# Head mixing beside the experts: two VectorE operations put into GpSimd's order

## The chip, the cores and the metric

One core of one Trainium2 chip. The time is device microseconds of one execution, here the median of three runs of the kernel. PE is TensorE, DVE is VectorE, ACT is ScalarE, POOL is GpSimd, SP is SyncE.

## What is computed

A network of four layers on 32 sequences of 141 tokens with 128 features (64 image patches and 77 text tokens), each step a layer norm, a block and a residual addition. Three of its steps matter here:

```python
# experts: h += sum over 8 experts of weight * (gelu(x @ w1[e]) @ w2[e]), the first 1024 tokens are routed
h = jax.nn.gelu(xg @ w1[e], approximate=False)
y = jnp.where((bin_ids == e)[:, None], h @ w2[e], y)
...
# attention of layer 1: of each token with itself, over its 8 heads of 16 features
attn = jnp.einsum('bwhd,bwgd->bwhg', q, k) * SCALE
attn = jax.nn.softmax(attn, axis=-1)
out = jnp.einsum('bwhg,bwgd->bwhd', attn, v)
...
out = out @ w_proj.T + b_proj
```

The attention of layer 1 mixes heads, not tokens, so a tile of 128 tokens is a piece of work of its own: 36 tiles in all. Tokens that no expert touches have their input ready before the experts run, so 27 of the 36 tiles are mixed beside the experts and the last 9 in the stage behind them.

## The kernel before

The program runs in stages, and between two stages all engines meet. Each engine has its own block of code per stage and its queue in exactly the order in which that block issues; semaphores hold an instruction, and everything queued behind it on its engine, until its inputs are there.

`HeadMixing` holds the steps of one tile `n`. TensorE projects q and k into PSUM (`project_qk`) and v (`project_v`); ScalarE copies q and k to SBUF (`leave_qk`). GpSimd multiplies all pairs of heads, 128x1024 elements (`products`, L990). VectorE sums them to 64 scores (`scores`, L1004), takes the maxima of the 8 rows (L1006) and subtracts them (L1010, tile `shifted`). ScalarE takes the exponential (`exponentials`, L974, tile `weight`). VectorE multiplies with v (`mix`, L1020), sums the weights (L1022) and the products (L1026) and inverts the sum (L1028); GpSimd scales (`scale`, L998), TensorE turns three tiles at once (`turn`, L959), and ScalarE writes them over the normed input (`leave_turned`, L979). Scores, maxima and products have 3 slots, shifted and weight tiles 6.

`experts_and_mixing` (from L1031) interleaves that with the experts. There are 16 steps `m`, one for each of 8 experts and two chunks of 512 tokens: four up-projections (`up`, L1076) into two PSUM banks, four gelus of them (`gelus`, L1121), four down-projections into one bank (`down`, L1085), and on VectorE `add_part`: the product with the tokens' shares (L1164, tile `part`), which sets the bank free, and its addition to `h` (L1167). Nine groups `g` of three tiles each hold two steps, the last two groups one:

- TensorE: `down` of the step before, `up`, `turn` of group g-1, two `project_qk`, `project_v`, then `down`, `up`, one `project_qk`.
- ScalarE: `gelus`, `leave_turned`, two `leave_qk`, `gelus`, one `leave_qk`, and the three exponentials of the next group; the first three exponentials stand ahead of the first gelus. Exponential and gelu need different tables, so each group loads two.
- GpSimd: four `products` ahead, then for each tile n the products of n+4 and the scaling of n.
- VectorE: the scores run three tiles ahead of the mix, with a part behind the first mix of a group and behind the third scores.

`mixing_and_projection` (from L1190) does the last 9 tiles in three groups and multiplies finished tiles with the output weights (`project`, L1229); VectorE adds each of its 8 results to `h` (`add`, L1298), and TensorE waits for that before the next. Its `products`, `scores` and `scale` come from the same class, and on VectorE the fourth scores precede the first mix.

The lines that set these orders are the loops in the engines' blocks:

```python
for n in range(4):
    mixing.products(pool, n)
for n in range(LAST):
    if n + 4 < LAST:
        mixing.products(pool, n + 4)
    mixing.scale(pool, n)
```

Of the kernel before, what the change touches and what calls it, by code (L numbers as in the profile page):

```python
# [18 lines left out]
ALU = mybir.AluOpType  # L19
# [3 lines left out]
P = 128  # L23
# [7 lines left out]
CHUNK = 512  # L31
# [873 lines left out]
class HeadMixing:  # L905
# [76 lines left out]
    def products(self, pool, n):  # L982
# [6 lines left out]
        wide = [P, self.HEADS, self.HEADS, self.HD]  # L989
        pool.tensor_tensor(self.prod[s][:], q.unsqueeze(2).broadcast_to(wide), k.unsqueeze(1).broadcast_to(wide), ALU.mult).then_inc(self.prod_made, 1)  # L990

    def scale(self, pool, n):
        s = n % self.SLOTS
        pool.wait_ge(self.mixed_made, n + 1)
        pool.wait_ge(self.inv_made, n + 1)
        if n >= self.WIDE:
            pool.wait_ge(self.turn_made, n // self.SLOTS - 1)
        pool.tensor_tensor(self.scaled[n % self.WIDE][:].rearrange("p (h d) -> p h d", d=self.HD), self.mixed[s][:],  # L998
                           self.inv[s][:].unsqueeze(2).broadcast_to([P, self.HEADS, self.HD]), ALU.mult).then_inc(self.scaled_made, 1)

    def scores(self, ve, n):
        s = n % self.SLOTS
        ve.wait_ge(self.prod_made, n + 1)
        ve.tensor_reduce(self.score[s][:], self.prod[s][:], AX.X, ALU.add).then_inc(self.score_made, 1)  # L1004
        ve.wait_ge(self.score_made, n + 1)
        ve.tensor_reduce(self.top[s][:], self.score[s][:], AX.X, ALU.max).then_inc(self.top_made, 1)  # L1006
        ve.wait_ge(self.top_made, n + 1)
        if n >= self.WIDE:
            ve.wait_ge(self.weight_made, n - self.WIDE + 1)
        ve.tensor_tensor(self.shifted[n % self.WIDE][:], self.score[s][:], self.top[s][:].unsqueeze(2).broadcast_to([P, self.HEADS, self.HEADS]),  # L1010
                         ALU.subtract).then_inc(self.shifted_made, 1)

    def mix(self, ve, n):
        s = n % self.SLOTS
# [16 lines left out]
def experts_and_mixing(nc, core, dram, share):  # L1031
# [9 lines left out]
    with ExitStack() as ctx:  # L1041
# [15 lines left out]
        with nc.Block() as block:  # L1057
            @block.sync
            def _(sp):
                for e in range(EXPERTS):  # L1060
                    if e >= 2:
                        sp.wait_ge(down_made, CHUNKS * (e - 1))
                    sp.dma_start(w1[e % 2][:], dram["m_w1"][e]).then_inc(w_in[e % 2], 16)
                    sp.dma_start(w2[e % 2][:], dram["m_w2"][e]).then_inc(w_in[e % 2], 16)

            @block.tensor
            def _(pe):
                def up(m):
                    e, c = m // CHUNKS, m % CHUNKS
                    if c == 0:  # L1070
                        pe.wait_ge(w_in[e % 2], 32 * (e // 2 + 1))
                    for f in range(FC):
                        k = FC * m + f
                        if k >= 2:
                            pe.wait_ge(gelu_made, k - 1)
                        pe.matmul(up_ps[k % 2][:], w1[e % 2][:, f * P:(f + 1) * P], core.normed[:, c * CHUNK:(c + 1) * CHUNK],  # L1076
                                  start=True, stop=True).then_inc(up_made, 1)

                def down(m):
                    e, c = m // CHUNKS, m % CHUNKS  # L1080
                    pe.wait_ge(gelu_made, FC * (m + 1))
                    if m:
                        pe.wait_ge(part_made, m)
                    for f in range(FC):
                        mm = pe.matmul(down_ps[:], w2[e % 2][:, f], hid[m % 2][:, f], start=(f == 0), stop=(f == FC - 1))  # L1085
                    mm.then_inc(down_made, 1)

                def project_qk(n):
                    if n < LAST:
                        mixing.project_qk(pe, n)  # L1090

                for n in range(5):
                    project_qk(n)
                mixing.project_v(pe, 0)
                for g in range(GROUPS):
                    steps = steps_of(g)
                    if g:
                        down(steps[0] - 1)
                    up(steps[0])
                    if g:  # L1100
                        mixing.turn(pe, g - 1)
                    project_qk(OF * g + 5)
                    project_qk(OF * g + 6)
                    if g + 1 < GROUPS:
                        mixing.project_v(pe, g + 1)
                    if len(steps) > 1:
                        down(steps[0])
                        up(steps[1])
                    project_qk(OF * g + 7)
                down(STEPS - 1)  # L1110
                mixing.turn(pe, GROUPS - 1)

            @block.scalar
            def _(act):
                def gelus(m):
                    if m >= 2:
                        act.wait_ge(down_made, m - 1)
                    for f in range(FC):
                        k = FC * m + f
                        act.wait_ge(up_made, k + 1)  # L1120
                        act.activation(hid[m % 2][:, f], up_ps[k % 2][:], ACT.Gelu).then_inc(gelu_made, 1)  # L1121

                def leave_qk(n):
                    if n < LAST:
                        mixing.leave_qk(act, n)

                for n in range(5):
                    leave_qk(n)
                for n in range(OF):
                    mixing.exponentials(act, n)  # L1130
                for g in range(GROUPS):
                    steps = steps_of(g)
                    gelus(steps[0])
                    if g:
                        mixing.leave_turned(act, g - 1)
                    leave_qk(OF * g + 5)
                    leave_qk(OF * g + 6)
                    if len(steps) > 1:
                        gelus(steps[1])
                    leave_qk(OF * g + 7)  # L1140
                    if g + 1 < GROUPS:
                        for j in range(OF):
                            mixing.exponentials(act, OF * (g + 1) + j)
                mixing.leave_turned(act, GROUPS - 1)

            @block.gpsimd
            def _(pool):
                for n in range(4):
                    mixing.products(pool, n)
                for n in range(LAST):  # L1150
                    if n + 4 < LAST:
                        mixing.products(pool, n + 4)
                    mixing.scale(pool, n)

            @block.vector
            def _(ve):
                def add_part(m):
                    e, c = m // CHUNKS, m % CHUNKS
                    if c == 0:
                        ve.wait_ge(core.share_in, 16 * (e + 1))  # L1160
                    if m >= 2:
                        ve.wait_ge(core.routed, m - 1)
                    ve.wait_ge(down_made, m + 1)
                    ve.tensor_tensor(part[c][:], down_ps[:], share[:, e, c * CHUNK:(c + 1) * CHUNK], ALU.mult).then_inc(part_made, 1)  # L1164
                    ve.wait_ge(part_made, m + 1)
                    h_c = core.h[:, c * CHUNK:(c + 1) * CHUNK]
                    ve.tensor_tensor(h_c, h_c, part[c][:], ALU.add).then_inc(core.routed, 1)  # L1167

                def scores(n):
                    if n < LAST:  # L1170
                        mixing.scores(ve, n)

                for n in range(OF):
                    scores(n)
                for g in range(GROUPS):
                    n, steps = OF * g, steps_of(g)
                    scores(n + 3)
                    mixing.mix(ve, n)
                    if g:
                        add_part(steps[0] - 1)  # L1180
                    scores(n + 4)
                    mixing.mix(ve, n + 1)
                    scores(n + 5)
                    if len(steps) > 1:
                        add_part(steps[0])
                    mixing.mix(ve, n + 2)
                add_part(STEPS - 1)


def mixing_and_projection(nc, core):  # L1190
# [11 lines left out]
    with ExitStack() as ctx:  # L1202
# [15 lines left out]
        with nc.Block() as block:  # L1218
# [55 lines left out]
            @block.gpsimd  # L1274
            def _(pool):
                for n in range(4):
                    mixing.products(pool, OF * GROUPS[0] + n)
                for n in range(OF * GROUPS[0], LAST):
                    if n + 4 < LAST:
                        mixing.products(pool, n + 4)  # L1280
                    mixing.scale(pool, n)
# [1073 lines left out]
```

## Time and profile before

| What | us |
|---|---|
| Median of 3 runs | 2287.45 (2287.28 to 2287.95) |
| Profiled execution | 2285.53 |
| its span | 2283.8 |
| TensorE, VectorE, ScalarE, GpSimd busy | 1647.3, 1665.4, 1344.0, 655.4 |
| Stage of experts and mixing | 380 to 542 |
| Stage of mixing and projection | 555 to 629 |

The page gives busy time over the whole run, and its stages have different limits; the stages of the table are about a tenth of the run together. In the rows below, times in a timeline count from the start of the span. A name such as `a_prod` stands for all buffers of that name, and for both `prod` and `prod2` of the class; `a1b` is the second stage's. What stands in brackets is how long the engine was idle just before, and what ended that.

### The profile page before, as it was taken

Reading aid. Unit: us, or ns where it says so; the run is one execution under the profiler, and the core shown is the slowest. Engines: PE = TensorE matmul, PEld = TensorE weight load, DVE = VectorE, ACT = ScalarE, POOL = GpSimd, SP = SyncE. Lnnn points to the kernel's source line nnn. Section 1 sums busy time; section 2 is a strip of 40 time slices with the busy share of each in tenths; the row PEclk is TensorE's granted clock in tenths of the full one; section 3 lists DMA queues with packets and bytes.
Section 4 is the critical chain, followed back from the end, with each engine's and each line's share of the span. In section 5 each row is a group of like instructions: output and inputs, shape, how many; then the busy total and the mean of one; then the engine's idle time right before and its main releaser. Section 6 shows DMA issues by size and latency. Waiting matters only on the chain. (4 is left out here: it accounts for less than half of the span.)

```text
span 2283.8 us, 43627 instructions
## 1 busy us (share of the span) xinstructions
PE 1647.3 (72%) x14668; PEld 1127.0 (49%) x14668; DVE 1665.4 (73%) x4251; ACT 1344.0 (59%) x3256; POOL 655.4 (29%) x1009
## 2 busy tenths in 40 slices
PE   3479995997645555655555798676666699999975
PEld 1278882443522222222223464465555478888843
DVE  3646666998779888988855555789999646566554
ACT  1138872443039999999963301179999456666630
POOL 1135553443200000000002222256666323333313
PEclk8689997997669999999987756889999789999985
DMA  5000002000000000000000000000000000000001
GB/s 146 1 8 15 15 10 93 28 28 1 1 5 1 1 1 1 1 1 1 1 1 0 0 0 0 1 10 10 10 9 10 1 1 1 1 2 1 1 1 41
DMA packets 28992, 26.40 MB, mean 12 GB/s; under 512 B 11170, under 2 KB 23120, under 8 KB 28672
## 3 DMA queue, kind: packets, MB, share of 16 engines
q1 hardware_dynamic: 27360, 22.26, 3.3%
q8 instruction: 106, 1.74, 0.3%
q0 software_dynamic: 864, 1.43, 0.3%
q14 instruction: 86, 0.70, 0.1%
q10 hardware_dynamic: 576, 0.26, 0.0%
HBM read 16.96 MB, written 2.34 MB: 8 GB/s over the span
## 5 line engine op out<-in xcount | busy, mean ns | idle before, releaser
L1395 PE MATMUL f_sum_ps<-f_value,f_cols 128*32 128x282 f32 x4096 | 271.2, 406 | 234.7 <-ACT f_value L1411 216.7
L1395 PEld LDWEIGHTS f_sum_ps<-f_value,f_cols 128*32 128x32 f32 x4096 | 121.6, 110 | 384.3 <-ACT f_value L1411 268.4
L1411 ACT ACTIVATE f_value<-f_sin_at 128x4512 f32<-128x4512 int16 x64 | 252.9, 3951 | 11.1 <-DVE f_sin_at L1450 11.1
L1411 ACT ACTIVATE f_value<-f_cos_at 128x4512 f32<-128x4512 int16 x64 | 252.9, 3951 | 0.0
L349 POOL TENSOR_TENSOR a_ln_sq<-a_ln_cent 128x282 f32<-128x282 f32 x26 | 17.1, 656 | 605.0 <-DVE a_ln_cent L368 605.0
L1442 DVE TENSOR_SCALAR f_angle<-normed,f_scale,f_shift 128x2256 int16<-128x2256 f32 x128 | 180.1, 1449 | 0.0
L777 PE MATMUL f_s_ps<-f_k_all,f_qbd 128*128 128x141 f32 x576 | 98.7, 311 | 96.0 <-ACT f_prob L854 86.6
L1893 POOL TENSOR_TENSOR a_prob<-a_prob,a_rinv 128x384 f32<-128x384 f32 x96 | 79.5, 828 | 247.8 <-DVE a_rinv L2062 247.8
L2015 ACT ACTIVATE a_prob<-a_s_ps,a_negmax 128x141 f32<-128x141 f32 x288 | 105.3, 375 | 76.0 <-DVE a_negmax L2050 73.8
L777 PEld LDWEIGHTS f_s_ps<-f_k_all,f_qbd 128*128 128x128 f32 x576 | 79.3, 200 | 118.8 <-ACT f_prob L854 70.1
L1450 DVE TENSOR_SCALAR f_sin_at<-f_angle 128x4512 int16<-128x4512 int16 x64 | 85.4, 1335 | 42.1 <-ACT f_value L1411 41.7
L762 POOL TENSOR_TENSOR f_prob<-f_prob,f_left 128x423 f32<-128x423 f32 x96 | 98.7, 1028 | 42.9 <-DVE f_left L881 28.1
L582 POOL TENSOR_TENSOR a_prob<-a_prob,a_rinv 128x423 f32<-128x423 f32 x96 | 85.2, 888 | 87.8 <-DVE a_rinv L667 87.6
L2070 DVE COPY a_pt_rest<-a_rest_ps 13x128 f32<-13x128 f32 x288 | 81.2, 282 | 40.0 <-PE a_rest_ps L1951 35.9
L652 ACT ACTIVATE a_prob<-a_s_ps,a_negmax 128x141 f32<-128x141 f32 x288 | 104.1, 375 | 0.4 <-DVE a_negmax L661 0.4
L826 ACT ACTIVATE f_pt<-f_pt_ps 71x384 f32<-71x384 f32 x192 | 93.1, 485 | 17.9 <-PE f_pt_ps L787 17.9
L602 PE MATMUL a_s_ps<-a_k_all,a_qbd 128*128 128x141 f32 x576 | 94.1, 303 | 13.1 <-DMA a_qbd<-a_q_all 11.7
L765 POOL TENSOR_TENSOR f_prob<-f_prob,f_rinv 128x423 f32<-128x423 f32 x96 | 85.2, 888 | 62.4 <-DVE f_rinv L888 62.2
L1933 PEld LDWEIGHTS a_s_ps<-normed,a_y 128*128 128x128 f32 x576 | 80.8, 192 | 35.4 <-issue 19.0
L854 ACT ACTIVATE f_prob<-f_s_ps,f_negmax 128x141 f32<-128x141 f32 x288 | 88.1, 377 | 13.4 <-ACT f_negmax L848 9.8
L602 PEld LDWEIGHTS a_s_ps<-a_k_all,a_qbd 128*128 128x128 f32 x576 | 78.6, 199 | 26.2 <-issue 26.0
L1933 PE MATMUL a_s_ps<-normed,a_y 128*128 128x141 f32 x576 | 89.2, 291 | 2.0 <-ACT a_prob L2015 2.0
(364 smaller groups left out, 4521.6 us busy)
## 6 DMA issues: line engine op xcount, KB each, us to landing
m_share<-expert_share SPq DMA_DIRECT2D x8, 512.0 KB, 6.9
m_w<-in_m_w SPq DMA_DIRECT2D x16, 256.0 KB, 2.8
f_qbd<-f_q_all SPq DMA_DIRECT2D x256, 8.8 KB, 1.8
a_qbd<-a_q_all SPq DMA_DIRECT2D x128, 17.6 KB, 1.9
out_h<-h SPq DMA_DIRECT2D x4, 564.0 KB, 4.3
tok_x<-in_x SPq DMA_DIRECT2D x4, 512.0 KB, 10.0
h<-in_txt POOLq DMA_DIRECT2D x1, 1232.0 KB, 12.0
w_f_we<-in_f_we SPq DMA_DIRECT2D x1, 1024.0 KB
```

The lines of the kernel that those rows point to most:

```text
L602: mm = pe.matmul(scores(d)[:, t], qbd[b // 2 % 2][:, b % 2, r0:r0 + P], k_all[:, b * SEQ:(b + 1) * SEQ], start=True, stop=True)
L652: a = act.activation(prob[d % 5][:, t, 0:SEQ], scores(d)[:, t], ACT.Exp, bias=negmax[d % 3][:, t:t + 1], accum_out=rsum[d % 3][:, t:t + 1])
L762: pool.tensor_tensor(pr, pr, left[m % 3][:], ALU.mult).then_inc(mask_made, 1)
L777: mm = pe.matmul(scores(d)[:, t], qbd[b % 2][:, r0:r0 + P], k_all[:, b * SEQ:(b + 1) * SEQ], start=True, stop=True)
L826: act.activation(pt[b % 2][:, f, g * GROUP:(g + 1) * GROUP], pt_ps[n % 3][0:HALF, 0:GROUP], ACT.Copy, scale=1.0 / FLAG).then_inc(pt_sb, 1)
L854: a = act.activation(prob[d % 4][:, t, 0:SEQ], scores(d)[:, t], ACT.Exp, bias=negmax[d % 3][:, t:t + 1])
L1395: mm = pe.matmul(sum_ps[j % 2][q][32 * p:32 * (p + 1), 0:N], cols[:, j, r, cs], value[a % 3][:, i, t0:t0 + N], start=(r == 0 and cs == 1), ...
L1411: act.activation(value[a % 3][:], at[k % 2][:], ACT.Sin, bias=-math.pi, scale=STEP).then_inc(value_made, 1)
L1442: ve.tensor_scalar(angle[:, i], core.normed[:, c * T:(c + 1) * T], scale[:, n:n + 1], shift[:, n:n + 1], ALU.mult, ALU.add).then_inc(angle ...
L1450: ve.tensor_scalar(sin_at[s][:], angle[:], LUT - 1, None, ALU.bitwise_and).then_inc(sin_at_made, 1)
L1933: mm = pe.matmul(scores(d)[:, t], y[b % 2][:, r0:r0 + P], x_of(b), start=True, stop=True)
L2015: a = act.activation(prob[d % 4][:, t], scores(d)[:, t], ACT.Exp, bias=negmax[d % 3][:, t:t + 1], accum_out=rsum[d % 3][:, t:t + 1])
```

## The change

The subtraction of the maxima leaves `scores` on VectorE for a new `shift` on GpSimd, in both stages. In the loop ahead of the groups it stands behind each of the first three products; after that `shift` of n+3 stands ahead of the products of n+4. The addition of a part to `h` leaves VectorE too: `weigh_part` keeps the product with the shares there, and GpSimd's `add_part` adds it, one group's first part behind the products of the second tile, the other at the group's end. The scores get a wait: their slot is free only when GpSimd has made the subtraction three tiles back. Nothing moves on TensorE, ScalarE or the DMA queues.

```diff
--- before.py
+++ after.py
@@ -989,6 +989,14 @@
         wide = [P, self.HEADS, self.HEADS, self.HD]
         pool.tensor_tensor(self.prod[s][:], q.unsqueeze(2).broadcast_to(wide), k.unsqueeze(1).broadcast_to(wide), ALU.mult).then_inc(self.prod_made, 1)
 
+    def shift(self, pool, n):
+        s = n % self.SLOTS
+        pool.wait_ge(self.top_made, n + 1)
+        if n >= self.WIDE:
+            pool.wait_ge(self.weight_made, n - self.WIDE + 1)
+        pool.tensor_tensor(self.shifted[n % self.WIDE][:], self.score[s][:], self.top[s][:].unsqueeze(2).broadcast_to([P, self.HEADS, self.HEADS]),
+                           ALU.subtract).then_inc(self.shifted_made, 1)
+
     def scale(self, pool, n):
         s = n % self.SLOTS
         pool.wait_ge(self.mixed_made, n + 1)
@@ -1001,14 +1009,11 @@
     def scores(self, ve, n):
         s = n % self.SLOTS
         ve.wait_ge(self.prod_made, n + 1)
+        if n >= self.SLOTS:
+            ve.wait_ge(self.shifted_made, n - 2)
         ve.tensor_reduce(self.score[s][:], self.prod[s][:], AX.X, ALU.add).then_inc(self.score_made, 1)
         ve.wait_ge(self.score_made, n + 1)
         ve.tensor_reduce(self.top[s][:], self.score[s][:], AX.X, ALU.max).then_inc(self.top_made, 1)
-        ve.wait_ge(self.top_made, n + 1)
-        if n >= self.WIDE:
-            ve.wait_ge(self.weight_made, n - self.WIDE + 1)
-        ve.tensor_tensor(self.shifted[n % self.WIDE][:], self.score[s][:], self.top[s][:].unsqueeze(2).broadcast_to([P, self.HEADS, self.HEADS]),
-                         ALU.subtract).then_inc(self.shifted_made, 1)
 
     def mix(self, ve, n):
         s = n % self.SLOTS
@@ -1145,16 +1150,34 @@
 
             @block.gpsimd
             def _(pool):
+                def add_part(m):
+                    c = m % CHUNKS
+                    pool.wait_ge(part_made, m + 1)
+                    h_c = core.h[:, c * CHUNK:(c + 1) * CHUNK]
+                    pool.tensor_tensor(h_c, h_c, part[c][:], ALU.add).then_inc(core.routed, 1)
+
                 for n in range(4):
                     mixing.products(pool, n)
-                for n in range(LAST):
-                    if n + 4 < LAST:
-                        mixing.products(pool, n + 4)
-                    mixing.scale(pool, n)
+                    if n < OF:
+                        mixing.shift(pool, n)
+                for g in range(GROUPS):
+                    steps = steps_of(g)
+                    for j in range(OF):
+                        n = OF * g + j
+                        if n + 3 < LAST:
+                            mixing.shift(pool, n + 3)
+                        if n + 4 < LAST:
+                            mixing.products(pool, n + 4)
+                        if j == 1 and g:
+                            add_part(steps[0] - 1)
+                        mixing.scale(pool, n)
+                    if len(steps) > 1:
+                        add_part(steps[0])
+                add_part(STEPS - 1)
 
             @block.vector
             def _(ve):
-                def add_part(m):
+                def weigh_part(m):
                     e, c = m // CHUNKS, m % CHUNKS
                     if c == 0:
                         ve.wait_ge(core.share_in, 16 * (e + 1))
@@ -1162,9 +1185,6 @@
                         ve.wait_ge(core.routed, m - 1)
                     ve.wait_ge(down_made, m + 1)
                     ve.tensor_tensor(part[c][:], down_ps[:], share[:, e, c * CHUNK:(c + 1) * CHUNK], ALU.mult).then_inc(part_made, 1)
-                    ve.wait_ge(part_made, m + 1)
-                    h_c = core.h[:, c * CHUNK:(c + 1) * CHUNK]
-                    ve.tensor_tensor(h_c, h_c, part[c][:], ALU.add).then_inc(core.routed, 1)
 
                 def scores(n):
                     if n < LAST:
@@ -1177,14 +1197,14 @@
                     scores(n + 3)
                     mixing.mix(ve, n)
                     if g:
-                        add_part(steps[0] - 1)
+                        weigh_part(steps[0] - 1)
                     scores(n + 4)
                     mixing.mix(ve, n + 1)
                     scores(n + 5)
                     if len(steps) > 1:
-                        add_part(steps[0])
+                        weigh_part(steps[0])
                     mixing.mix(ve, n + 2)
-                add_part(STEPS - 1)
+                weigh_part(STEPS - 1)
 
 
 def mixing_and_projection(nc, core):
@@ -1275,7 +1295,11 @@
             def _(pool):
                 for n in range(4):
                     mixing.products(pool, OF * GROUPS[0] + n)
+                    if n < OF:
+                        mixing.shift(pool, OF * GROUPS[0] + n)
                 for n in range(OF * GROUPS[0], LAST):
+                    if n + 3 < LAST:
+                        mixing.shift(pool, n + 3)
                     if n + 4 < LAST:
                         mixing.products(pool, n + 4)
                     mixing.scale(pool, n)
```

GpSimd's queue at the start of the stage of experts, before: five products, then scalings and products in turn (`a_prod` is the product of q and k).

```order
L1146 UNCONDITIONAL_BRANCH
L990 TENSOR_TENSOR a_prod<-a_qk 128x1024 x5
L998 TENSOR_TENSOR a_scaled<-a_mixed,a_inv 128x128
L990 TENSOR_TENSOR a_prod<-a_qk 128x1024
L998 TENSOR_TENSOR a_scaled<-a_mixed,a_inv 128x128
```

The same place in the changed kernel:

```order
L990 TENSOR_TENSOR a_prod<-a_qk 128x1024
L997 TENSOR_TENSOR a_shifted<-a_score,a_top 128x64
L990 TENSOR_TENSOR a_prod<-a_qk 128x1024
L997 TENSOR_TENSOR a_shifted<-a_score,a_top 128x64
L990 TENSOR_TENSOR a_prod<-a_qk 128x1024
L997 TENSOR_TENSOR a_shifted<-a_score,a_top 128x64
L990 TENSOR_TENSOR a_prod<-a_qk 128x1024
L997 TENSOR_TENSOR a_shifted<-a_score,a_top 128x64
L990 TENSOR_TENSOR a_prod<-a_qk 128x1024
L1006 TENSOR_TENSOR a_scaled<-a_mixed,a_inv 128x128
```

A subtraction, which reads what VectorE makes of the product ahead of it, now stands between every two products. The stage of mixing and projection begins in the same way.

GpSimd's queue at the end of the stage of experts, before:

```order
L998 TENSOR_TENSOR a_scaled<-a_mixed,a_inv 128x128
L990 TENSOR_TENSOR a_prod<-a_qk 128x1024
L998 TENSOR_TENSOR a_scaled<-a_mixed,a_inv 128x128
L990 TENSOR_TENSOR a_prod<-a_qk 128x1024
L998 TENSOR_TENSOR a_scaled<-a_mixed,a_inv 128x128 x5
L1057 UNCONDITIONAL_BRANCH
```

and in the changed kernel, from the last product on:

```order
L990 TENSOR_TENSOR a_prod<-a_qk 128x1024
L1157 TENSOR_TENSOR h<-h,m_part 128x512
L1006 TENSOR_TENSOR a_scaled<-a_mixed,a_inv 128x128
L997 TENSOR_TENSOR a_shifted<-a_score,a_top 128x64
L1006 TENSOR_TENSOR a_scaled<-a_mixed,a_inv 128x128 x2
L1157 TENSOR_TENSOR h<-h,m_part 128x512
L1006 TENSOR_TENSOR a_scaled<-a_mixed,a_inv 128x128 x2
L1157 TENSOR_TENSOR h<-h,m_part 128x512
L1062 UNCONDITIONAL_BRANCH
```

The last subtraction has an addition and a scaling ahead of it, and the last addition to `h` is GpSimd's last instruction of the stage.

## Rows read from the trace of the kernel before

**Rows 1.** Windows, a steady group and TensorE's restart: PE, PEld, DVE, ACT, POOL, clock, DMA.
```profile
421.51:439.65 18.14, 16.72 (x48) 7.91 (x47) 17.10 (x26) 9.04 (x17) 8.12 (x7) 1.00 0.10 30
...
393.00:396.00 3.00, 2.10 (x3) 1.07 (x4) 2.97 (x5) 1.32 (x3) 0.85 (x1) 0.50 0.00 0
```

**Rows 2.** Timeline, one steady group: start us, us, engine, line, operation [idle <-releaser].
```profile
408.23 0.55 ACT L974 ACTIVATE a_weight<-a_shifted 128x64 f32<-128x64 f32 x3
...
411.33 1.28 ACT L1121 ACT_TABLE_LOAD   x1 [2.56 <-PE m_up_ps L1076]
...
413.28 1.98 PE L1076 MATMUL m_up_ps<-normed,m_w 128*128 128x512 f32 x4 [1.17 <-ACT m_hid L1121]
```

**Rows 3.** Waits over the stage of experts (385 to 550): us, times, longest.
```profile
ACT a_weight L974 <- DVE a_shifted L1010: 4.9, 3, 2.5
...
PE a_turn_ps L959 <- POOL a_scaled L998: 2.4, 1, 2.4
...
PE m_down_ps L1085 <- DVE m_part L1164: 1.1, 1, 1.1
```

**Rows 4.** Groups by line, same stretch: busy us, mean ns, idle before.
```profile
L1010 DVE TENSOR_TENSOR a_shifted<-a_score,a_top 128x64 f32<-128x64 f32 x27 | 24.6, 911 | 0.9
...
L1167 DVE TENSOR_TENSOR h<-h,m_part 128x512 f32<-128x512 f32 x16 | 11.1, 692 | 0.6
```

**Rows 5.** Timeline of the opening of the experts' stage.
```profile
382.34 11.51 POOL L990 TENSOR_TENSOR a_prod<-a_qk 128x1024 f32<-128x1024 f32 x5 [12.87 <-ACT a_qk L966]
...
384.71 1.22 DVE L1004 TENSOR_REDUCE a_score<-a_prod 128x64 f32<-128x1024 f32 x1 [4.38 <-POOL a_prod L990]
...
385.96 0.22 DVE L1006 TENSOR_REDUCE a_top<-a_score 128x8 f32<-128x64 f32 x1
...
390.82 0.82 DVE L1010 TENSOR_TENSOR a_shifted<-a_score,a_top 128x64 f32<-128x64 f32 x1
...
393.25 1.09 ACT L1121 ACTIVATE m_hid<-m_up_ps 128x512 f32<-128x512 f32 x2
```

**Rows 6.** Timeline of a steady group: VectorE to GpSimd, and GpSimd's restart.
```profile
412.65 0.19 DVE L1028 RECIPROCAL a_inv<-a_total 128x8 f32<-128x8 f32 x1
...
412.98 0.41 POOL L998 TENSOR_TENSOR a_scaled<-a_mixed,a_inv 128x128 f32<-128x128 f32 x1 [2.72 <-DVE a_inv L1028]
...
416.63 2.35 POOL L990 TENSOR_TENSOR a_prod<-a_qk 128x1024 f32<-128x1024 f32 x1 [3.24 <-ACT a_qk L966]
```

**Rows 7.** Timeline of the end of the experts' stage.
```profile
529.36 0.23 DVE L1010 TENSOR_TENSOR a_shifted<-a_score,a_top 128x64 f32<-128x64 f32 x1
529.50 1.21 DVE L1020 TENSOR_TENSOR a_prod<-a_weight,a_v_ps 128x1024 f32<-128x1024 f32 x1
...
535.23 3.67 PE L1085 MATMUL m_down_ps<-m_hid,m_w 128*128 128x512 f32 x8 [1.07 <-DVE m_part L1164]
...
540.68 0.64 DVE L1164 TENSOR_TENSOR m_part<-m_down_ps,m_share 128x512 f32<-128x512 f32 x1
...
541.93 0.49 ACT L979 ACTIVATE normed<-a_turn_ps 128x384 f32<-128x384 f32 x1 [7.09 <-PE a_turn_ps L959]
542.69 0.12 POOL L347 MEMSET normed<- 128x24 f32 x1 [1.40 <-POOLq L1057]
```

**Rows 8.** Timeline of the stage of mixing and projection.
```profile
556.51 11.54 POOL L990 TENSOR_TENSOR a1b_prod<-a1b_qk 128x1024 f32<-128x1024 f32 x5 [9.06 <-ACT a1b_qk L966]
...
568.06 1.21 DVE L1020 TENSOR_TENSOR a1b_prod<-a1b_weight,a1b_v_ps 128x1024 f32<-128x1024 f32 x1
...
572.41 4.41 PE L1229 MATMUL wp_y_ps<-normed,wp_w_par 32*128 32x144 f32 x64 [1.39 <-DVE h L1298]
...
584.31 1.54 DVE L1010 TENSOR_TENSOR a1b_shifted<-a1b_score,a1b_top 128x64 f32<-128x64 f32 x1
```

**Rows 9.** Groups by line on GpSimd, whole run: other two-input operations.
```profile
L762 POOL TENSOR_TENSOR f_prob<-f_prob,f_left 128x423 f32<-128x423 f32 x96 | 98.7, 1028 | 42.9 <-DVE f_left L881 28.1 <-ACT f_prob L854 14.6
...
L1896 POOL TENSOR_TENSOR a_rest<-a_prob,a_rinv 128x39 f32<-128x39 f32 x96 | 24.4, 254 | 0.0
...
L990 POOL TENSOR_TENSOR a1b_prod<-a1b_qk 128x1024 f32<-128x1024 f32 x9 | 20.9, 2344 | 9.1 <-ACT a1b_qk L966 9.1
```

## The prediction

> **What bounds the kernel now.** I first split the stage of experts and mixing by its groups (three mixing tiles and two expert steps each), since the share of busy time over the whole run says nothing about one stage. A steady group takes 18.14 us with VectorE busy for 17.10 us of it, TensorE for 16.72 us, GpSimd for 8.12 us, at a granted clock of 1.00 [rows 1]. That looks like a VectorE bound, and both edits of the change relieve VectorE. So the next view is who waits for whom. In the steady groups TensorE stands idle for ScalarE's hidden values (1.17 us), ScalarE had to load its table for them once TensorE's matmul was there, having waited 2.56 us for that, and the exponentials before it ran three in a row with no wait [rows 2]. Over the whole stage ScalarE waited for a shifted tile three times (4.9 us), TensorE for VectorE's product with the shares once (1.1 us) and for a scaled tile once (2.4 us) [rows 3]; none of these lies in a steady group, as the timelines place them in the opening and the end. TensorE and ScalarE pace the groups by themselves, and VectorE, nearly full, follows them with 1 us idle a group, waiting for products whose input ScalarE has left late: GpSimd itself waits 3.24 us for it [rows 6].
>
> Three places are different. In the opening of the stage GpSimd makes five products back to back (11.51 us, 2.30 each), VectorE turns each into scores, maxima and a shifted tile, and ScalarE takes the first three shifted tiles before its first gelu at 393.25; the third ends at 390.82 + 0.82 = 391.64 [rows 5]. In the end of the stage VectorE is late: the last down-projection waits 1.07 us for it, and two mixes and the last part stand between that and the next stage [rows 7]. The third is the stage of mixing and projection, where TensorE waits for VectorE's residual additions [rows 8].
>
> **The change, part by part.** The nearest rows to the two operations on GpSimd are 254 ns for 39 columns, 0.41 us for 128, 1028 ns for 423 and 2344 for 1024 [rows 6, 9]. Between 39 and 128 columns the line gives 0.30 us for the 64 columns of a subtraction (bounds 0.25 and 0.41); between 423 and 1024 it gives 1.22 us for the 512 columns of an addition (bounds 1.03 and 2.34), 0.5 more than VectorE's 692 ns [rows 4]. A hand-over from VectorE to GpSimd is 412.98 - 412.65 - 0.19 = 0.14 us [rows 6]. The Trainium skill (GPSIMD Engine Reference, section 4.1 Engine selection) advises VectorE for such element-wise work and puts GpSimd at about twice its time for two inputs, which would make the addition 1.38 and add 0.2 us to the sum.
>
> *Steady groups, six and a bit of them: 0.* VectorE loses three subtractions (911 ns in the mean, much of it a wait for GpSimd, below) and two additions, about 4 us a group [rows 4]; what covers it is that TensorE and ScalarE don't wait for VectorE there [rows 2, 3]. GpSimd gains 3 x 0.30 + 2 x 1.22 = 3.3 us on 8.12 of 18.14 [rows 1], so it does not fill up. Its own chain also holds: each group it restarts at the product that waits for ScalarE [rows 6]; walked forward by the durations here with the new waits, it has emptied its queue some 2.5 us before that (an estimate). With both operations at their upper bounds it would need 2.6 us more, and still the exponentials, the only readers of shifted tiles, come some 5 us later. The new wait of the scores for the subtraction three tiles back, whose slot they overwrite, is met two rounds earlier: 0.
>
> *Opening of the experts: +3.5.* Here the order of GpSimd matters: the subtraction stands between two products and waits for VectorE's maxima, so products no longer run back to back. One round is product and hand-over 384.71 - 382.34 = 2.37, scores to the end of the maxima 385.96 + 0.22 - 384.71 = 1.47, hand-over 0.14, subtraction 0.30, together 4.28 us against 2.3 [rows 5]. The third shifted tile is there at 382.34 + 3 x 4.28 = 395.18 in place of 391.64: +3.54. The first gelu, and with it TensorE, starts that much later and passes it on through all groups, as they pace themselves. TensorE resumes at a granted clock of 0.50, the lower level of 1.2 GHz, already now [rows 1], so I put no cost on the longer pause.
>
> *End of the experts: -0.5, so +3.0 by then.* The last subtraction (before 529.36 to 529.59) is behind an addition and a scaling on GpSimd, 1.22 + 0.41 = 1.6 us after the last product, about when the maxima are there; it ends 0.2 later relative to the rest, +3.7, and ScalarE's last gelus with it. VectorE starts its mix after the maxima, not after the subtraction, and its part is ready at +3.4; TensorE's last down-projection (535.23) waits for that later one of the two, +3.4. Then VectorE has one addition less: from 529.50 to 540.68 it took 11.18 us, now 11.18 - 0.69 = 10.49, and it starts at about 529.36 + 3.54 = 532.9, where the subtraction stood; its last part begins at 543.4 (+2.7) and ends 0.64 later; with 0.14 and an addition of 1.22 on GpSimd h is complete at 545.4. ScalarE's last copy, 541.93 + 0.49 = 542.42 before, moves to 545.1. Before, the next stage began at 542.69, 0.27 behind the last engine; now at 545.67: +3.0 [rows 7].
>
> *Mixing and projection: +3.7.* VectorE makes four tiles of scores before its first mix, so the fourth product counts: 556.51 + 3 x 4.28 + 2.37 = 571.72, maxima at 573.19, first mix at 573.2 in place of 568.06: +5.1 [rows 8]. Given back: the subtraction that took 1.54 us behind a product of GpSimd, 1.46 to the next start, less 0.3 that VectorE now waits for that tile's product (GpSimd's round of 4.28 against scores and mix on VectorE, 1.47 + 2.48, the mix as half of 535.23 - 529.50 - 0.64 - 0.14 [rows 7]); and 0.15 each at two places. At the places between where VectorE waits for TensorE's projection, which itself waited for an addition, nothing is saved [rows 8]. 5.14 - 1.16 - 0.3 = 3.7.
>
> Sum 3.5 - 0.5 + 3.7 = **+6.7 us**. The profiled execution took 2285.53 (span 2283.8), 1.9 below the median of the runs, 2287.45; I add the sum to the median: **2294.2 us**, +0.29%. A difference under about 0.2% (4.6 us) could not be told from none.
>
> **Rivals.** *VectorE paces the groups after all, not slower.* For it speaks its 17.10 of 18.14 us [rows 1], and what its subtractions suffer: 0.23 us alone [rows 7], 1.54 beside a product [rows 8], so they wait for GpSimd. By the Trainium skill (SBUF — State Buffer, section Who interferes with whom) a VectorE instruction with two SBUF inputs is locked out while GpSimd reads SBUF, one with at most one such input is not; by that rule the wait leaves VectorE and does not come back on GpSimd, and the trace agrees with the first half. If VectorE's part or a scaled tile released TensorE in each group, the group would fall to TensorE's own 16.6 to 16.7, 1.4 to 1.5 us less, seven times: about -10, and the sum is -3.3: 2284. It decides from 1 us a group on. Against it: rows 3 know one such wait each. Chance 0.08.
>
> *The opening is hidden or smaller:* the stage's stall is partly regained in the first two groups or at the end, or products start before the maxima are awaited. For it: VectorE has 4 us a group to spare. Against it: in the opening TensorE has nothing to do but wait for gelu. One of the two openings hidden gives +3.0 to +3.7: 2291. Chance 0.13.
>
> *GpSimd becomes the bound:* each tile a closed round of product, scores, mix and scaling, 4.28 + 2.5 + 0.41 = 7.2 us, three of them 21.6 a group with 2.4 for the additions: 24 against 18.14, seven times: +41, 2335. It would need VectorE's mix between the maxima and the next product, which the order on GpSimd doesn't ask for (scaling stands behind the product). Chance 0.03.
>
> *The change doesn't do what it says*: the built order on GpSimd shows the subtractions and additions there. A clock that rises later behind the longer pause adds 1 to 3 us: 2296. Chance 0.06, part of slower.
>
> **Numbers.** Forecast 0.70, the others as said. Within the forecast the unknowns are the subtraction (-0.3 to +0.7 over six rounds), the addition (-0.2 to +1.1, at the very end), and about 1 us of the runs: 2292 to 2296.5. To leave out no more than 2 in 10 it reaches to the case of one opening hidden, 2289, and up to 2297.5. Slower by over 0.2%: most of the forecast and the clock case, and GpSimd bound: 0.76. Within: 0.19. Faster by over 0.2%, which needs the first rival beside hidden openings: 0.05.
>
> **What the changed profile must show.** Products in both openings 4.3 us apart, not 2.3; the first gelu 3.5 later; steady groups still 18.14 long with VectorE near 13 to 14 busy; subtractions on GpSimd near 0.30 and additions near 1.2; the stage after the experts 3.0 later, the one after the projection 6.7. Groups shorter than 18 us would prove me wrong on the bound; an opening under 3 us longer, on the stall.

## The result, and the profile after

The changed kernel takes 2292.94 us (median of 16 runs), the kernel before 2286.24 (median of 16); the ratio is 1.0023, 95% interval 1.0014 to 1.0032. That is +5.3 us (3.2 to 7.3), slower, where +6.7 was forecast; as a time, 2292.94 against 2294.2, with a range of 2289 to 2297.5. The two medians alone lie 6.7 us apart, the means 5.3; I go by the ratio and its interval. The profiled execution of the changed kernel took 2294.97 us (span 2293.2), the longest of its 16, so profiles are compared below by stage and not as a whole.

The openings first. The timeline of the changed kernel, experts' opening (answers to [rows 5]):

```profile
383.30 2.33 POOL L990 TENSOR_TENSOR a_prod<-a_qk 128x1024 f32<-128x1024 f32 x1 [12.87 <-ACT a_qk L966]
...
386.92 0.22 DVE L1016 TENSOR_REDUCE a_top<-a_score 128x8 f32<-128x64 f32 x1
387.22 0.29 POOL L997 TENSOR_TENSOR a_shifted<-a_score,a_top 128x64 f32<-128x64 f32 x1 [1.59 <-DVE a_top L1016]
387.47 2.33 POOL L990 TENSOR_TENSOR a_prod<-a_qk 128x1024 f32<-128x1024 f32 x1
...
395.55 0.29 POOL L997 TENSOR_TENSOR a_shifted<-a_score,a_top 128x64 f32<-128x64 f32 x1 [1.59 <-DVE a_top L1016]
...
397.44 1.08 ACT L1126 ACTIVATE m_hid<-m_up_ps 128x512 f32<-128x512 f32 x2
```

Products start 4.17 us apart; GpSimd stands idle for 1.59 us in each round, and the row names VectorE's maxima as what ended it. This execution is 0.96 us later already at the start of the stage (381.61 against 380.65), so the first gelu is 3.23 us later within the stage.

The windows view of a steady group, the same columns as [rows 1], and the waits over the stage, as [rows 3]:

```profile
425.72:443.86 18.14, 16.72 (x48) 7.90 (x48) 12.91 (x21) 9.04 (x17) 11.39 (x12) 1.00 0.09 31
```

```profile
POOL a_shifted L997 <- DVE a_top L1016: 19.1, 13, 1.6
...
ACT a_weight L974 <- POOL a_shifted L997: 6.5, 2, 3.9
...
PE a_turn_ps L959 <- POOL a_scaled L1006: 1.7, 1, 1.7
...
PE m_down_ps L1090 <- DVE m_part L1187: 0.7, 1, 0.7
```

VectorE went from 17.10 to 12.91 us busy a group, GpSimd from 8.12 to 11.39, and the group is 18.14 long as before. The groups by line give what each operation costs on GpSimd (busy us, mean ns, idle before):

```profile
L1157 POOL TENSOR_TENSOR h<-h,m_part 128x512 f32<-128x512 f32 x16 | 20.2, 1266 | 0.2
...
L997 POOL TENSOR_TENSOR a_shifted<-a_score,a_top 128x64 f32<-128x64 f32 x27 | 7.9, 294 | 19.2 <-DVE a_top L1016 19.1
```

The end of the experts' stage, timeline, as [rows 7]; ScalarE's last copy, too, is there before GpSimd's addition ends at 545.94, and the next stage starts 0.32 behind that:

```profile
539.25 3.67 PE L1090 MATMUL m_down_ps<-m_hid,m_w 128*128 128x512 f32 x8 [0.71 <-DVE m_part L1187]
...
543.96 0.64 DVE L1187 TENSOR_TENSOR m_part<-m_down_ps,m_share 128x512 f32<-128x512 f32 x1
...
544.68 1.26 POOL L1157 TENSOR_TENSOR h<-h,m_part 128x512 f32<-128x512 f32 x1
545.22 0.49 ACT L979 ACTIVATE normed<-a_turn_ps 128x384 f32<-128x384 f32 x1 [6.00 <-PE a_turn_ps L959]
546.26 0.12 POOL L347 MEMSET normed<- 128x24 f32 x1 [0.31 <-POOLq L1062]
```

And mixing and projection, as [rows 8]: the first mix comes 4.76 us later within the stage than before (18.00 against 13.24 after its start).

```profile
558.57 2.34 POOL L990 TENSOR_TENSOR a1b_prod<-a1b_qk 128x1024 f32<-128x1024 f32 x1 [8.57 <-ACT a1b_qk L966]
...
562.74 2.33 POOL L990 TENSOR_TENSOR a1b_prod<-a1b_qk 128x1024 f32<-128x1024 f32 x1
...
574.87 1.21 DVE L1025 TENSOR_TENSOR a1b_prod<-a1b_weight,a1b_v_ps 128x1024 f32<-128x1024 f32 x1
```

### The profile page after: what moved, and what is told of

It is laid out like the page before. It is cut to its first block and busy times, and to the rows that moved or that the text cites. A ratio compares the mean times of both kernels' runs of the same rounds, so it can differ in the third digit from the quotient of the medians.

```text
span 2293.2 us, 43660 instructions
## 1 busy us (share of the span) xinstructions
PE 1642.0 (72%) x14668; PEld 1123.5 (49%) x14668; DVE 1625.4 (71%) x4199; ACT 1343.6 (59%) x3256; POOL 684.7 (30%) x1061
```

## How the experiments are compared

A difference of 0.2% of the run is hard to time, but the two stages can be cut out of every profile. The table takes the starts of four TensorE instructions from each timeline: first projection of q and k of the experts' stage, first matmul of the layer norm behind it, first projection of q and k of the second stage, first matmul of the next layer norm. "Group" is the distance of two `turn`s. The code shown with an experiment is the telling part of its edit, not always all of it. us, one profiled execution each; the ratio is that of all runs to the kernel before, with its 95% interval.

| Kernel | first gelu | experts | group | layer norm | projection | ratio |
|---|---|---|---|---|---|---|
| before | 12.60 | 162.08 | 18.14 | 12.09 | 74.55 | 1 |
| changed | 15.83 | 164.69 | 18.14 | 10.57 | 77.59 | 1.0023 (1.0014 to 1.0032) |
| changed, again | 15.83 | 164.92 | 18.14 | 10.57 | 77.56 | |
| late_open | 13.25 | 163.32 | 18.14 | 11.90 | 72.33 | 0.9998 (0.9988 to 1.0008) |
| late_open, again | 13.28 | 163.38 | 18.14 | 11.89 | 72.32 | |
| shift_only | 15.84 | 165.07 | 18.14 | 10.01 | 77.64 | 1.0013 (1.0002 to 1.0024) |
| add_only | 12.59 | 161.62 | 18.14 | 10.57 | 74.61 | 0.9994 (0.9984 to 1.0003) |
| best | 12.58 | 161.35 | 18.14 | 10.58 | 71.90 | 0.9995 (0.9986 to 1.0005) |
| add_twice | 15.85 | 167.15 | 18.14 | 11.71 | 77.60 | 1.0031 (1.0017 to 1.0046) |
| plain_before | 11.18 | 172.29 | 17.2 to 21.1 | 12.08 | 74.54 | 1.0049 (1.0032 to 1.0066) |
| plain_after | 14.43 | 155.19 | 16.86 | 10.57 | 77.65 | 0.9972 (0.9961 to 0.9984) |
| early_before | 12.59 | 171.75 | 17.2 to 21.3 | 10.57 | 74.59 | 1.0035 (1.0024 to 1.0046) |
| early_after | 15.85 | 155.75 | 16.86 | 12.09 | 77.56 | 0.9982 (0.9968 to 0.9996) |
| early_best | 12.59 | 152.39 | 16.86 | 11.60 | 71.85 | 0.9938 (0.9918 to 0.9959) |

## Experiments on the cost: the openings

**late_open**: the subtraction one product later in the openings of both stages.

```diff
                 for n in range(4):
                     mixing.products(pool, n)
-                    if n < OF:
-                        mixing.shift(pool, n)
+                    if n:
+                        mixing.shift(pool, n - 1)
```

> The changed kernel with one thing altered: in both openings GpSimd makes the subtraction of a tile one product later (product 0, product 1, subtraction 0, product 2, subtraction 1, product 3, subtraction 2), so that VectorE's scores and maxima run beside a product. Theory (the openings cost the time): the third subtraction in the experts' opening ends 0.6 us later than in the kernel before (was 3.2), the stage of experts takes about 162.0 us (before 162.0, changed 164.65), the stage of mixing and projection about 73.5 (before 74.55, changed 77.6); the whole about 5.5 to 6 us below the changed kernel, so some 0.5 to 1 us below the kernel before. Rival (GpSimd's extra work in the groups costs the time): both stages stay within 0.5 us of the changed kernel's.

Measured: the first gelu 0.65 later than before instead of 3.23, and the stage of mixing and projection 5.3 us shorter than in the changed kernel, even 2.2 shorter than before, 1.2 more than I expected. Most of that lies in the opening: the first mix comes 12.86 us after the stage's start, 0.38 earlier than before, as the fourth tile's subtraction (0.85 us beside a product) no longer stands on VectorE ahead of it; I had left that out. With ratio 0.9998 (0.9988 to 1.0008) no cost of the change can be measured any more. The rival is out. But the experts' stage took 163.3, not 162.0. The windows view says why (columns as in [rows 1], the clock third from the end):

```profile
395.60:397.60 2.00, 2.00 (x3) 0.97 (x4) 1.79 (x5) 0.41 (x1) 2.00 (x2) 0.50 0.00 0
397.60:399.60 2.00, 2.00 (x5) 0.88 (x4) 1.97 (x3) 0.81 (x2) 0.31 (x2) 0.50 0.00 0
399.60:401.60 2.00, 2.00 (x8) 1.73 (x7) 1.65 (x4) 1.16 (x3) 0.90 (x1) 0.51 0.00 0
```

In the kernel before, at the same distance behind TensorE's restart:

```profile
393.90:395.90 2.00, 2.00 (x3) 0.96 (x4) 2.00 (x4) 0.43 (x1) 0.00 (x0) 0.50 0.00 0
395.90:397.90 2.00, 2.00 (x6) 1.03 (x5) 1.93 (x5) 0.95 (x2) 0.40 (x1) 0.67 0.00 0
397.90:399.90 2.00, 2.00 (x12) 1.47 (x11) 2.00 (x4) 0.89 (x3) 1.40 (x1) 1.00 0.00 0
```

TensorE stays at 0.50, its lower level of 1.2 GHz, for 6.0 us after it resumes (5.9 in the expectation below), against 3.3, and does the same work 1.3 us slower: from there to the first `turn` it takes 22.52 us, in the kernel before 21.20.

**late_again**: the same kernel once more.

> The same kernel as late_open. There TensorE ran at the lower clock for 5.9 us after it resumed at the first gelus, in all other kernels for 3.2 to 3.5, and the stage of experts was 1.3 us longer than I expected. Theory (the time of the clock's rise varies from execution to execution): with the rise at 3.3 us again the stage takes 162.0 us. Rival (the later rise belongs to this order): 163.3 again.

Measured 163.38, with the same late rise of the clock. My theory falls: the later rise belongs to this order, in two executions of two. Why it rises later there is open; TensorE had 7.45 us of idle time before it resumed, in the kernel before 6.79, in the changed one 10.03, and those two have the early rise, so the length of the pause alone does not explain it. The expectation's "in all other kernels" is too wide: the rise comes 3.3 to 4.0 us after the restart in the other kernels with the gelu, 4.7 in `plain_before` and 5.2 in `plain_after`. Nor does it repeat exactly: 3.5 us in the changed kernel, 4.0 when that ran again.

**shift_only**: the addition back on VectorE.

```diff
                     ve.tensor_tensor(part[c][:], down_ps[:], share[...], ALU.mult).then_inc(part_made, 1)
+                    ve.wait_ge(part_made, m + 1)
+                    h_c = core.h[:, c * CHUNK:(c + 1) * CHUNK]
+                    ve.tensor_tensor(h_c, h_c, part[c][:], ALU.add).then_inc(core.routed, 1)
```

> Half of the change: the subtraction on GpSimd as in the changed kernel, the addition of a part to h back on VectorE. Theory (the subtraction's place in the openings is the cost, VectorE's additions are covered): openings of 3.2 and 4.8 us as in the changed kernel, stage of experts 164.6 to 165 us, stage of mixing and projection 77.6, whole about +5.5 to +6 us on the kernel before. Rival (the addition, 1.27 us on GpSimd against 0.69 on VectorE, is the larger part): within 2 us of the kernel before.

Measured: both stages as expected, 165.07 and 77.64, together +6.1 us on before. The runs give +3.0 (0.5 to 5.5), less than that; in this profile the layer norm between the two stages is 2.1 us shorter than before, which would make it +4.0, but whether the other executions have that isn't shown. In the two stages the subtraction alone carries the whole cost. VectorE's additions stand here as in the kernel before, but seven of the 16 now run beside a product of GpSimd and take 2.3 to 2.6 us instead of 0.69. The groups stay at 18.14 even so.

**add_only**: the subtraction back on VectorE, as in the kernel before; only `add_part` moves.

```diff
-                        if n + 3 < LAST:
-                            mixing.shift(pool, n + 3)
```

> The other half: the addition on GpSimd, the subtraction back on VectorE. Theory: openings as before, steady groups 18.14 us long though VectorE has 1.4 us a group less to do, and the end within 0.3 us of the kernel before (one addition less on VectorE, a slower one on GpSimd at the very end); stage of experts 162.0 plus or minus 0.3, the whole within 0.5 us of the kernel before. Rival (VectorE paces the groups): groups shorter by up to 1.4 us, the stage by up to 10.

Measured: the groups at 18.14, the stage 0.46 us shorter, a little more than my 0.3. The runs can't tell it from before (0.9994, 0.9984 to 1.0003). So within what can be measured the addition costs nothing and gives next to nothing.

## Experiments on the cover: who paces the groups

**add_twice**: GpSimd makes each addition a second time, into a spare tile.

```diff
+                    if m:
+                        pool.wait_ge(core.routed, m)
+                    pool.tensor_tensor(spare[:], h_c, part[c][:], ALU.add)
                     pool.tensor_tensor(h_c, h_c, part[c][:], ALU.add).then_inc(core.routed, 1)
```

> The changed kernel with GpSimd's addition doubled: a first copy of each goes to a spare tile that nobody reads (a semaphore wait that is already met is added). GpSimd gets 2.5 us more a group. Theory (GpSimd has that slack in its queue, and TensorE with ScalarE pace the groups): groups stay at 18.14 us with GpSimd at 13.9 busy; only the end of the stage is later, by one addition, 1.3 us. Rival (GpSimd is near the bound): groups longer by up to 2.5 us, the stage by up to 17.

Measured: groups at 18.14, so GpSimd's slack is real. The stage is 2.5 us longer, not 1.3: the doubled addition also stands in front of the last subtraction, which comes 1.2 us later within the stage and holds the last gelus, for which TensorE's last up-projections wait. VectorE's last part is then 1.25 us later, and the doubled addition behind it adds the expected 1.2.

**plain_before** and **plain_after**: a copy in place of the gelu in each kernel, so that the groups need no change of table.

```diff
-                        act.activation(hid[m % 2][:, f], up_ps[k % 2][:], ACT.Gelu).then_inc(gelu_made, 1)
+                        act.activation(hid[m % 2][:, f], up_ps[k % 2][:], ACT.Copy).then_inc(gelu_made, 1)
```

> The changed kernel with a copy in place of the gelu of the hidden values (that part of the computation is left out), so that ScalarE need not change its table for each group. Theory (TensorE and ScalarE pace the groups, in part by the table load that comes only when the first up-projection is there): TensorE's wait of 1.17 us goes and the groups fall to 16.8 to 17.0 us. Rival (something else paces them): they stay at 18.14.

> The kernel before with the same copy in place of the gelu. VectorE is busy 17.10 us of its 18.14 there. Theory: the groups fall, but not as far, as VectorE becomes the bound: 17.2 to 17.6 us, with VectorE's idle time near 0.2 and TensorE waiting for VectorE's part or the scaled tiles. So what the change frees on VectorE is worth 0.3 to 0.7 us a group here and nothing with the gelu. Rival (VectorE's load is no bound there either): 16.8 to 17.0 as with the changed kernel.

Measured: 16.86 in the changed kernel as expected. In the kernel before the groups got longer, 19.3 us in the mean (17.2 to 21.1), although a wait was taken away. I had the direction of the difference and not its size: 2.5 us a group, not 0.7. Five of its 16 additions took 2.8 us, each beside a product of GpSimd; `early_before` below has the same, and the profile of it is shown there. In the longest group, 21.06 us, TensorE's granted clock fell as well, to 0.92 in the mean.

**early_before**, **early_after**, **early_best**: the computation complete again; one gelu of one column behind the exponentials of a group loads the table early.

```diff
                         for j in range(OF):
                             mixing.exponentials(act, OF * (g + 1) + j)
+                        act.activation(warm[:, g:g + 1], core.eps[:], ACT.Gelu)
```

> The kernel before with one more instruction a group on ScalarE: a gelu of one column into a spare tile right behind the exponentials, so that the gelu table is loaded while TensorE still works on a down-projection. Nothing else changes. Theory (with the table out of TensorE's way VectorE's order becomes the bound, as with the copies): groups get no shorter, up to 19.3 us, the kernel 0 to 10 us slower than before. Rival (TensorE's 1.17 us are simply gained): groups of 16.9 us, the whole 8 us faster.

> The changed kernel with the same early table load. Theory: VectorE has 5 us a group to spare there, so the groups fall by TensorE's wait of 1.17 us to 16.9, six or seven times: 7 to 8 us below the changed kernel, some 2 us below the kernel before. Rival (GpSimd or VectorE becomes the bound at 17 us): groups of 17.5 or more.

`early_best` rests on **best**, in which VectorE keeps the subtractions that stand on a path:

```diff
-                        mixing.scores(ve, n)
+                        mixing.scores(ve, n, own=n < OF or n == LAST - 1)
...
-                        if n + 3 < LAST:
+                        if n + 3 < LAST - 1:
                             mixing.shift(pool, n + 3)
```

with `own` making the subtraction there, the openings' products back to back on GpSimd, and the last addition on VectorE.

> The change without its costs: VectorE makes the subtractions of the first three tiles of each stage and of the last tile of the experts' stage, and the last addition; GpSimd makes all others. Theory: openings as before; the experts' end 0.5 to 1.1 us earlier than before (VectorE has one addition less in front of the last two mixes); in mixing and projection the subtraction that stood 1.54 us behind a product is gone, with two of 0.15: stage 1.5 to 1.8 us shorter than before. Whole 2 to 3 us below the kernel before (about -0.1%), 7 to 8 below the changed kernel. Rival (moving work to GpSimd costs in itself): slower than the kernel before.

> The version with VectorE's subtractions in the openings and at the end, with the early table load. Theory: groups of 16.9 us and openings as before: 10 to 12 us below the kernel before, about -0.5%, faster than both kernels. Rival: groups stay at 18.14 and it equals the version without the early load.

Measured: the early table load makes the kernel before slower, 1.0035, and the changed one faster than before, 0.9982. In the two stages `early_after` is 9.0 us below the changed kernel, where 7 to 8 were expected for the whole. `best` alone shortens both stages, by 0.7 and 2.7 us (1.5 to 1.8 expected for the second: the fourth tile's subtraction left out again), which its runs don't confirm: 0.9995, 0.9986 to 1.0005. `early_best` has 0.9938 (0.9918 to 0.9959), 2271.7 us: 14 us below the kernel before (9 to 19); 12.4 us less stand in the two stages of its profile.

Why the same edit goes both ways is in the profile of `early_before`. Groups by line, and the waits:

```profile
L990 POOL TENSOR_TENSOR a_prod<-a_qk 128x1024 f32<-128x1024 f32 x26 | 60.7, 2339 | 4.8 <-ACT a_qk L966 4.8
L1010 DVE TENSOR_TENSOR a_shifted<-a_score,a_top 128x64 f32<-128x64 f32 x27 | 29.9, 1106 | 0.9
L1169 DVE TENSOR_TENSOR h<-h,m_part 128x512 f32<-128x512 f32 x16 | 21.6, 1348 | 0.6
```

```profile
PE m_down_ps L1086 <- DVE m_part L1166: 13.0, 7, 2.8
```

one of its additions with the product beside it, timeline:

```profile
433.37 2.34 POOL L990 TENSOR_TENSOR a_prod<-a_qk 128x1024 f32<-128x1024 f32 x1
433.46 2.79 DVE L1169 TENSOR_TENSOR h<-h,m_part 128x512 f32<-128x512 f32 x1
```

and two of its groups, windows view, against one of `early_best`:

```profile
431.47:451.15 19.68, 16.81 (x48) 7.95 (x47) 19.41 (x27) 9.35 (x18) 8.10 (x6) 1.00 0.09 27
...
492.07:509.30 17.23, 16.58 (x49) 7.88 (x48) 16.95 (x23) 9.34 (x18) 8.12 (x6) 1.00 0.10 31
```

```profile
429.59:446.45 16.86, 16.60 (x48) 7.88 (x47) 12.91 (x21) 9.35 (x18) 11.40 (x11) 1.00 0.11 33
```

VectorE is busy for 19.41 of 19.68 us: now it paces the group, and TensorE waits for its part seven times (13.0 us) where it waited once [rows 3]. And the same VectorE instructions have become longer: the subtraction 911 to 1106 ns, the addition, which always took 692 [rows 4], 1348 in the mean. That mean hides two kinds: eleven of the 16 still take 0.69 us, and the five that begin just behind the start of a product of GpSimd take 2.8, ending 0.55 us behind the product. Both operations read two tiles in SBUF. In the kernel before none of the 16 additions overlapped with a product, here those five do. Over the stage that is 15.8 us more of VectorE. In the changed kernel GpSimd runs the same two operations at 294 and 1266 ns, and its products keep 2341. Which of the two moves `early_best` needs, the subtraction's or the addition's, was not tried.

**after_again**: the changed kernel once more.

> The changed kernel unaltered. Theory (what lies outside the two stages differs by chance): the stage of experts at 164.7 and that of mixing and projection at 77.6 within 0.1 us, but the layer norm between them anywhere from 10.0 to 12.1 and the rest behind them other than 1658.7 by some us. Rival (the changed order shortens the layer norm and lengthens the rest): 10.6 and 1658.7 again.

Measured: 164.92, 77.56, and the layer norm at 10.57 again, the rest behind the second stage 1659.2 (was 1658.7). The theory of chance is not borne out by this pair. The experts' stage missed the 0.1 us by another 0.1; TensorE's clock rose 4.0 us after the restart instead of 3.5, and the first `turn` came 0.25 later behind it. The rival does not follow either, as the other profiles show, in which the instructions of the layer norm and of the rest are unchanged too. The rest (the span less the start of the layer norm behind the second stage) takes 1649.4 to 1659.2 us over all 14 profiles: 1658.2 in `best`, which has the openings of the kernel before, and 1653.8 in `early_after`, which has those of the changed kernel. The layer norm takes 10.57 us in `early_before`, which has the order of the kernel before on GpSimd and VectorE, and 12.09 in `early_after`, which has the changed one.

## Why the prediction held, step by step

*Bound of the steady groups: right.* They stayed at 18.14 to the hundredth with VectorE at 12.91 and GpSimd at 11.39, in every kernel with the gelu's table load where it was. The saving of 4.2 us of VectorE a group was worth 0 there, as the waits had said [rows 3]. The rival in which VectorE paces the groups is out; it comes true of the kernel before only when TensorE's wait for the table is taken away.

*Opening of the experts, +3.5: measured +3.23.* The round was 4.17, not 4.28: the hand-over took 0.08 instead of 0.14, and a product starts 0.25 behind the subtraction's start though that lasts 0.29.

*End of the experts, -0.5: measured -0.6*, for +2.61 over the stage instead of +3.0. Within the stage TensorE's last down-projection came 3.06 us later (I had 3.4) and the last part 2.32 (2.7), both short by about what the opening was short of; the addition was 1.27 against my 1.22.

*Mixing and projection, +3.7: measured +3.04.* The opening is +4.76 instead of +5.1, from the same shorter round, and 1.7 was given back instead of 1.5. VectorE's wait for the product behind the vanished 1.54 us was 0.24 (I had 0.3), and the two other places gave back 0.26 each, not 0.15.

*Sum +6.7: the two stages give +5.65*, inside the interval of the measured +5.3 (3.2 to 7.3). Of the 1.05 us too much, about 0.7 are the round, three times in each opening; the rest is what the end and the second stage gave back beyond the sum.

*The clock: no cost, as I had put it.* In the changed kernel it rose 3.5 us after the restart against 3.3 before. The rival of a later rise came in `late_open`, not here.

*What the sum did not hold*: the layer norm between the stages was 1.52 us shorter. Its first 4 us ran at a clock of 0.66 before and 1.00 after (windows view, one row of each kernel):

```profile
542.70:546.70 4.00, 3.44 (x8) 1.85 (x8) 1.78 (x4) 1.31 (x3) 0.77 (x2) 0.66 0.00 2
```

```profile
546.30:550.30 4.00, 2.57 (x12) 1.43 (x16) 1.80 (x4) 1.91 (x3) 1.39 (x3) 1.00 0.01 2
```

And behind the second stage the profiled execution lost 4.3 us (1658.7 against 1654.4 of the span) where no instruction was changed. Two executions of the changed kernel agree on that and there is one of the kernel before; the runs as a whole (+5.3) leave nothing over on the average beyond the two stages. What moves these parts stays open. That the total agrees so well with the two stages rests on their evening out over the runs, which the prediction gave no reason for.

*Two rules that the prediction named.* The addition took 1266 ns on GpSimd and 692 on VectorE, 1.83 times as long. The Trainium skill (GPSIMD Engine Reference, section 4.1 Engine selection) has about twice, an estimate of 1.38 us here; the measured time lies between that and my 1.22, nearer to mine. VectorE's additions took 2.8 us beside a product of GpSimd and 0.69 without one (`early_before`), while on GpSimd all subtractions of the changed kernel took 291 to 298 ns and all additions 1263 to 1269. That agrees with the Trainium skill (SBUF — State Buffer, section Who interferes with whom), by which a VectorE instruction with two SBUF inputs contends with a GpSimd instruction that reads SBUF, and none of the wait came back on GpSimd.

## What to carry to other kernels

An engine that is 94% busy is not the bound as long as nobody who paces the stage waits for it; here 4.2 us a group taken off it gave 0. Work moved into another engine's queue costs where that queue feeds the engine that makes its input: in a pipeline's opening, product, reduction and subtraction became one round of 4.17 us instead of 2.3, so keep the first rounds where they were, or put the consumer one producer later. And try a relief together with the wait that hides it: the early table load was +8 us alone, the relief +5 us, or with the openings kept too small to measure (-1.1 us, -3.2 to +1.1), while the early load and that relief together are -14.

## What the runs showed that I had not expected

Taking 1.17 us of waiting from TensorE in each group made the kernel before 8 us slower (1.0035): five of VectorE's 16 additions then met products of GpSimd and took 2.8 us each instead of 0.69. And the clock of TensorE rose 3.3 to 4.0 us after its restart in the kernels before and changed, but 6.0 us after it in `late_open`, twice alike, at a cost of 1.3 us.
